# Row products of 162 columns in f32r, bias rests in f32r, and fewer semaphore waits, in an attention and mixture-of-experts kernel

**Profiler page.** The page is one execution under the profiler, slowest core; times in us unless marked ns, Lnnn a source line. Parts: engine busy times, 40 slices in busy tenths (PEclk is TensorE's granted clock), DMA queues, the critical chain, the costliest instruction groups (busy, mean ns, idle before and its releaser), DMA issues.

```text
span 83.9 us, 1388 instructions
## 1 busy us (share of the span) xinstructions
PE 79.0 (94%) x451; PEld 64.3 (77%) x451; DVE 59.0 (70%) x186; ACT 35.5 (42%) x76; POOL 21.1 (25%) x28
## 2 busy tenths in 40 slices
PE   5989899999999999999999999999999999999940
PEld 5969676986987868878887679869878588699930
DVE  0098897999699879983699869905994099179040
ACT  6005858914920476526202496327004861190000
POOL 2051609139910451060000730230002300600000
PEclk9999999999999999999999999999999999999999
DMA  0679997000000000030000000030000000300003
GB/s 28 163 225 303 344 414 308 0 4 0 8 0 0 0 0 0 8 123 6 0 0 0 0 0 0 0 125 8 0 4 0 0 0 0 125 0 8 0 6 119
DMA packets 1879, 4.89 MB, mean 58 GB/s; under 512 B 208, under 2 KB 720, under 8 KB 1744
## 3 DMA queue, kind: packets, MB, share of 16 engines
q1 hardware_dynamic: 1728, 4.52, 15.0%
q10 hardware_dynamic: 144, 0.28, 1.4%
HBM read 3.75 MB, written 1.05 MB: 57 GB/s over the span
## 4 chain that ended last, share of the span: by engine, by line
PE 85%; DMA 9%; ACT 1%; issue 1%; DVE 1%; DVEq 0%
PE ps_hid L660 8%; PE ps_hid L662 8%; PE ps_hid L661 8%; PE ps_y L714 7%; PE ps_y L717 7%; PE ps_y L715 7%; DMA w<-in_w 5%; PE ps_hid L690 4%; DMA x<-in_x 4%; PE ps_a L800 2%; PE ps_b L804 2%; PE ps_t L818 2%; PE ps_t L699 2%; PE ps_a L766 2%; PE ps_b L766 2%; PE ps_t L815 2%
## 5 line engine op out<-in xcount | busy, mean ns | idle before, releaser
L438 DVE SCALAR_TENSOR_TENSOR hid_lo<-ps_hid,unit_rest,hid_hi 128x512 fp32r<-128x512 f32 x32 | 22.5, 744 | 10.9 <-ACT hid_hi L351 10.9
L351 ACT ACTIVATE hid_hi<-ps_hid 128x512 fp32r<-128x512 f32 x32 | 16.5, 609 | 6.4 <-PE ps_hid L690 6.4
L660 PE MATMUL ps_hid<-xT_hi,w_hi 128*128 128x512 f32 x28 | 11.4, 408 | 0.0
L662 PE MATMUL ps_hid<-xT_hi,w_lo 128*128 128x512 f32 x28 | 11.0, 395 | 0.0
L661 PE MATMUL ps_hid<-xT_lo,w_hi 128*128 128x512 f32 x28 | 11.0, 394 | 0.0
L714 PE MATMUL ps_y<-hid_hi,w_hi 128*128 128x512 f32 x24 | 10.3, 428 | 0.0
L717 PE MATMUL ps_y<-hid_lo,w_hi 128*128 128x512 f32 x24 | 9.5, 397 | 0.0
L715 PE MATMUL ps_y<-hid_hi,w_lo 128*128 128x512 f32 x24 | 9.5, 396 | 0.0
L303 POOL TENSOR_TENSOR sc_lo<-sc,sc_hi 128x512 fp32r<-128x512 f32 x4 | 5.2, 1292 | 13.4 <-ACT sc_hi L378 13.4
L373 ACT ACTIVATE route<-ps_t 128x512 fp32r<-128x512 f32 x3 | 1.8, 598 | 14.2 <-PE ps_t L777 14.2
L280 POOL TENSOR_TENSOR rstd<-var_eps,minus_half 128x4 f32<-128x4 f32 x3 | 3.0, 1009 | 15.3 <-DVE var_eps L453 15.3
(11 more groups left out here) (145 smaller groups left out, 167.4 us busy)
## 6 DMA issues: line engine op xcount, KB each, us to landing
w<-in_w SPq DMA_DIRECT2D x2, 512.0 KB, 4.7
x_byT<-in_xT SPq DMA_DIRECT2D x1, 1024.0 KB, 8.8
x<-in_x SPq DMA_DIRECT2D x1, 768.0 KB, 6.9
outT_d<-outT SPq DMA_DIRECT2D x3, 256.0 KB, 2.5
early<-in_early ACTq DMA_DIRECT2D x1, 273.5 KB, 3.3
x<-in_x SPq DMA_DIRECT2D x1, 256.0 KB, 3.2
outT_d<-outT SPq DMA_DIRECT2D x2, 128.0 KB, 2.1
late<-in_late SPq DMA_DIRECT2D x1, 184.5 KB, 4.3
```

The costliest lines, as they stand in the source:

```text
L351: act.activation(hid_hi[:, b, :], hid_bank(k), ACT.Relu).then_inc(hid_hi_ready, 1)
L438: dve.scalar_tensor_tensor(hid_lo[:, b, :], hid_bank(k), unit_rest[:, b:b + 1], hid_hi[:, b, :].bitcast(F32), ALU.max, ALU.subtract).then_ ...
L660: pe.matmul(acc, w1_hi[:, w], cols(xT_hi, g), start=True, stop=False)
L662: pe.matmul(acc, w1_lo[:, w], cols(xT_hi, g), start=False, stop=False)
```

**Starting point.**

| | before |
|---|---|
| median of 3 runs | 85.25 us (85.06 to 85.45) |
| the profiled execution: its own time | 85.73 us |
| the profiled execution: span | 83.9 us |
| granted TensorE clock | 1.0 of full |
| chain that ended last | PE 85%, DMA 9%, ACT 1%, issue 1%, DVE 1% |

**Task.**

```python
def _L0_attn_ref(x, W_qkv, b_qkv):           # ALPHA = 0.99
    bs, sl, d = x.shape
    qkv = x @ W_qkv.T + b_qkv
    q, k, v = jnp.split(qkv, 3, axis=-1)
    idx = jnp.arange(sl)
    diff = (idx[:, None] - idx[None, :]).astype(jnp.float32)
    M = jnp.where(idx[:, None] >= idx[None, :], ALPHA ** diff, 0.0)
    dim_sqrt = jnp.float32(np.sqrt(d))
    scores = jnp.einsum('bqd,bkd->bqk', q, k) / dim_sqrt * M
    out = scores @ v
    return out

def _L0_ffn_ref(x, router_w, router_b, weights1, bias1, weights2, bias2):
    x_flat = x.reshape(-1, d)                 # 2048 tokens of 128
    logits = x_flat @ router_w.T + router_b   # 32 experts
    routed_idx = jnp.argmax(logits, axis=-1)
    def expert_mlp(w1, b1, w2, b2):           # 128 -> 32 -> 128
        h = jax.nn.relu(x_flat @ w1 + b1)
        return jax.nn.relu(h @ w2 + b2)
    y_all = jax.vmap(expert_mlp)(weights1, bias1, weights2, bias2)
    out_flat = y_all[routed_idx, jnp.arange(n)]
    return out_flat.reshape(b, k, d)

x = L0_attn_x                                 # 8 x 256 x 128, float32
xn = _layernorm(x, axis=-1)
x = x + _L0_attn_ref(xn, ...) + _L0_ffn_ref(xn, ...)
```

**Change tried.**

- The row products of groups 1 to 3 become three f32r products each, of 162 columns (one zero column is added), with the stationary operand from the split tokens. The row weights are split into a high part (ScalarE, in group 0) and a low part (GpSimd). Group 0 keeps its fp32 products.
- The rests of b1 go from eight fp32 products of one column to eight f32r products of two, on the high part of the second weights, and from behind the first scores to the middle of the hidden blocks of group 0.
- `row_products(1)` moves behind the second output block of group 0.
- Waits of TensorE that other waits already imply are left out, and some are joined into one.
- The bias of the scores gets a small buffer of its own (`lean_b`).

```diff
--- before.py
+++ after.py
@@ -51,7 +51,7 @@
 A_BK = A_BQ + 1
 A_K = A_BK + 1
 A_ROW = A_K + D
-A_W = A_ROW + VW
+A_W = A_ROW + VW + 1
 
 
 
@@ -112,12 +112,15 @@
         w2_hi = sb("w2_hi", [P, NB * D], F32R)
         w2_lo = sb("w2_lo", [P, NB * D], F32R)
 
-        row_w = early[:, A_ROW:A_W]
+        row_w = early[:, A_ROW:A_ROW + VW]
         row_b = late[:, L_ROW:L_DESC]
         g_hi = sb("g_hi", [P, D], F32R)
         g_lo = sb("g_lo", [P, D], F32R)
         u_col = sb("u_col", [P, 1])
+        lean_b = sb("lean_b", [P, 1])
         bqk = sb("bqk", [P, 1])
+        roww_hi = sb("roww_hi", [P, VW + 1], F32R)
+        roww_lo = sb("roww_lo", [P, VW + 1], F32R)
         ones = sb("ones", [P, P])
         minus_half = sb("minus_half", [P, NT])
         warm = sb("warm", [P, 1])
@@ -128,7 +131,7 @@
 
 
         unit_hi = sb("unit_hi", [P, NB], F32R)
-        unit_rest = sb("unit_rest", [P, NB])
+        unit_rest = sb("unit_rest", [P, NB, 2], F32R)
         rest_out = sb("rest_out", [P, 1])
         rest_back = sb("rest_back", [P, 1])
 
...
@@ -329,6 +333,8 @@
             pool.wait_ge(xn_ready, 2 * NT)
             split_w2(0)
             split_values(0)
+            pool.wait_ge(roww_hi_ready, 1)
+            pool.tensor_tensor(roww_lo[:], early[:, A_ROW:A_W], roww_hi[:].bitcast(F32), ALU.subtract).then_inc(roww_lo_ready, 1)
             split_scores(0)
             split_w2(1)
             norm_scale(2)
@@ -396,8 +402,8 @@
             act.wait_ge(xT_late_ready, 1)
             act.activation(xT_hi[:, first(1)], xk_first[1], ACT.Copy).then_inc(xT_hi_ready, 1)
             act.wait_ge(setup_mm, 2)
+            act.activation(lean_b[:], set_up_late[:, 0:1], ACT.Copy).then_inc(rowb_ready, 1)
             act.wait_ge(late_in, 16)
-            act.activation(row_b[:, D + E:VW], set_up_late[:, 0:1], ACT.Copy).then_inc(rowb_ready, 1)
             act.activation(b1_hi[:], late[:, L_B1:L_UNIT], ACT.Copy).then_inc(b1_ready, 1)
             act.activation(unit_hi[:], late[:, L_UNIT:L_W], ACT.Copy).then_inc(b1_ready, 1)
             act.activation(b2_parts[:], late[:, L_B2:L_B1], ACT.Copy).then_inc(b2_hi_ready, 1)
@@ -415,6 +421,7 @@
                 if g == 0:
                     act.activation(w2_hi[:, w2_late], w2[:, w2_late], ACT.Copy).then_inc(w2_hi_ready, 1)
                     value_hi(0)
+                    act.activation(roww_hi[:], early[:, A_ROW:A_W], ACT.Copy).then_inc(roww_hi_ready, 1)
                     act.wait_ge(rest_mm, 1)
                     act.activation(rest_out[:], ps_t[:, 0:1], ACT.Copy).then_inc(rest_ready, 1)
                     act.activation(rest_back[:], ps_t[:, 0:1], ACT.Copy, scale=-1.0).then_inc(rest_ready, 1)
...
@@ -591,7 +598,8 @@
             rank_top(0)
             dve.wait_ge(b1_ready, 2)
             build_gate()
-            dve.tensor_tensor(unit_rest[:], unit_hi[:].bitcast(F32), late[:, L_UNIT:L_W],
+            dve.tensor_tensor(unit_rest[:], unit_hi[:].bitcast(F32).unsqueeze(2).broadcast_to([P, NB, 2]),
+                              late[:, L_UNIT:L_W].unsqueeze(2).broadcast_to([P, NB, 2]),
                               ALU.subtract).then_inc(unit_ready, 1)
             dve.wait_ge(b2_hi_ready, 1)
             low = slice(E, BR)
@@ -654,8 +662,9 @@
                 w = slice(b * P, (b + 1) * P)
                 acc = hid_bank(k)
                 wait(pe, hid_lo_ready, k + 1 - RP)
-                wait(pe, xT_lo_ready, g + 2)
-                if g == 0:
+                if g > 0 and b == 0:
+                    wait(pe, xT_lo_ready, g + 2)
+                if g == 0 and b in W1_ENDS:
                     wait(pe, w1_lo_ready, pieces_for(W1_ENDS, b))
                 pe.matmul(acc, w1_hi[:, w], cols(xT_hi, g), start=True, stop=False)
                 pe.matmul(acc, w1_hi[:, w], cols(xT_lo, g), start=False, stop=False)
@@ -664,11 +673,9 @@
             def lead_hidden():
 
                 lead = [(ps_hid[b][:], slice(b * P, (b + 1) * P)) for b in range(QUAD)]
-                wait(pe, w1_hi_ready, 1)
-                wait(pe, xT_hi_ready, 2)
+
                 wait(pe, rowb_ready, 1)
                 wait(pe, g_lo_ready, 1)
-                wait(pe, u_ready, 1)
                 for acc, w in lead:
                     pe.matmul(acc, w1_hi[:, w], cols(xT_hi, 0), start=True, stop=False)
                 key_products(0)
@@ -683,8 +690,10 @@
             def quad_gates(g, q):
 
 
-                wait(pe, route_ready, g + 1)
-                wait(pe, gate_ready, 1)
+
+                if g == 0 and q == 0:
+                    wait(pe, gate_ready, 1)
+                    wait(pe, route_ready, 1)
                 for i in range(QUAD):
                     rows = slice(i * E, (i + 1) * E)
                     pe.matmul(hid_bank(g * NB + q * QUAD + i), gate[rows, q].rearrange("p e h -> p (e h)"),
@@ -692,11 +701,11 @@
 
             def rest_product():
 
+
                 wait(pe, unit_ready, 1)
-                wait(pe, w2_in, 16)
-                wait(pe, key_hi_ready, 1)
+                wait(pe, w2_hi_ready, 2)
                 for b in range(NB):
-                    part = pe.matmul(ps_t[:, 0:1], w2[:, b * D:(b + 1) * D], unit_rest[:, b:b + 1],
+                    part = pe.matmul(ps_t[:, 0:2], w2_hi[:, b * D:(b + 1) * D], unit_rest[:, b, :],
                                      start=b == 0, stop=b == NB - 1)
                 part.then_inc(rest_mm, 1)
 
@@ -705,15 +714,15 @@
                 w = slice(b * D, (b + 1) * D)
                 if b == 0:
                     wait(pe, out_ready, g)
-                    wait(pe, route_ready, g + 1)
-                    wait(pe, b2_ready, 1)
+                    if g == 0:
+                        wait(pe, b2_ready, 1)
                     pe.matmul(ps_y[:], b2_parts[:], cols(route, g), start=True, stop=False)
-                wait(pe, hid_hi_ready, k + 1)
-                if g == 0:
+
+                wait(pe, hid_lo_ready, k + 1)
+                if g == 0 and (b == 0 or b in W2_ENDS):
                     wait(pe, w2_lo_ready, pieces_for(W2_ENDS, b))
                 pe.matmul(ps_y[:], w2_hi[:, w], hid_hi[:, b, :], start=False, stop=False)
                 pe.matmul(ps_y[:], w2_lo[:, w], hid_hi[:, b, :], start=False, stop=False)
-                wait(pe, hid_lo_ready, k + 1)
                 pe.matmul(ps_y[:], w2_hi[:, w], hid_lo[:, b, :], start=False,
                           stop=b == NB - 1).then_inc(hid_used, 1)
 
@@ -723,16 +732,14 @@
                 w = slice(b * D, (b + 1) * D)
                 if b == 0:
                     wait(pe, out_ready, last)
-                    wait(pe, sc_ready, NG)
                     for h in range(2):
                         pe.matmul(last_y(h), b2_parts[:], half(route, h), start=True, stop=False)
-                wait(pe, hid_hi_ready, k + 1)
+                wait(pe, hid_lo_ready, k + 1)
                 if b < NB - 1:
                     for h, piece in enumerate(pieces):
                         pe.matmul(last_y(h), w2_hi[:, w], hid_hi[:, b, piece], start=False, stop=False)
                     for h, piece in enumerate(pieces):
                         pe.matmul(last_y(h), w2_lo[:, w], hid_hi[:, b, piece], start=False, stop=False)
-                wait(pe, hid_lo_ready, k + 1)
                 for h, piece in enumerate(pieces):
                     if b == NB - 1:
                         pe.matmul(last_y(h), w2_hi[:, w], hid_hi[:, b, piece], start=False, stop=False)
@@ -743,10 +750,11 @@
                         product.then_inc(half_mm, 1)
 
             def transpose_x(n):
-                wait(pe, key_hi_ready, n)
-                wait(pe, rest_ready, 2)
+
+                if n == 1:
+                    wait(pe, rest_ready, 2)
+                wait(pe, xn_ready, NT * (n + 1))
                 for t in range(NT):
-                    wait(pe, xn_ready, NT * n + t + 1)
                     part = pe.transpose(ps_t[:, t * P:(t + 1) * P], xn[:, t, :], ident)
                 part.then_inc(xT_mm, 1)
 
@@ -757,21 +765,35 @@
                 part.then_inc(xT_mm, 1)
 
             def row_products(n):
-                wait(pe, xT_ready, n + 1)
-                wait(pe, sc_ready, n)
+
+
+                if n == 1:
+                    wait(pe, sc_ready, 1)
+                if n == 0:
+                    wait(pe, xT_ready, 1)
+                elif n == 1:
+                    wait(pe, xT_lo_ready, 3)
+                    wait(pe, roww_lo_ready, 1)
                 for t in range(NT):
                     if n == 0 and t == HT:
                         wait(pe, xT_late_ready, 1)
-                    bank = (ps_a, ps_b)[t // 2]
-                    part = pe.matmul(bank[:, (t % 2) * SEQ:(t % 2) * SEQ + VW], xT[n % 2][:, t, :], row_w,
-                                     start=True, stop=True)
+                    start = (t % 2) * SEQ
+                    acc = (ps_a, ps_b)[t // 2][:, start:start + VW + (n > 0)]
+                    if n == 0:
```

(41 more changed lines are left out.)

**After the run.** The kernel now needs 0.85% more time.

| | before | changed |
|---|---|---|
| median | 85.22 us (85.06 to 85.45) | 86.05 us (85.94 to 86.30) |
| ratio | | 1.0085, 95% interval 1.0056 to 1.0114 |
| the profiled execution: time, span | 85.73, 83.9 us | 85.94, 84.2 us |
| TensorE instructions | 451 | 455 |

The change made the kernel slower by 0.7 to 0.8 us. That is under 1%, but the whole interval lies above 1. The two spans differ by 0.3 us only, because the first hidden product starts at 9.36 us in the profiled execution of before and at 8.79 in that of the changed kernel. Of these 0.57 us, 0.41 lie in the landing of the inputs: ScalarE's first split of the expert weights, which waits for their transfer, starts at 8.19 against 7.78 us.

The account below looks back on a forecast made before the run. The prediction took TensorE, busy 79.0 of 83.9 us, to bound the kernel, so its gains count almost in full. It summed 85.25 + 0.5 - 0.8 - 0.9 = 84.05, say 84.0 us, range 83.0 to 85.8.

Parts of the forecast that it names:

- f32r rows +0.5: Row products on TensorE: three f32r products at 0.105 us, 0.315 us a tile instead of 0.275, over 12 tiles: +0.5 us.
- f32r rests -0.8: Rests of b1 on TensorE: 16 instructions become 8, 1.68 to 0.84 us, so -0.8 us.
- waits left out -0.9: Gaps ahead of score, gate, attention and one-hot products: 1.8 us in all, half expected back, -0.9 us.
- The strongest rival named: Row products: f32r under 256 columns at the fp32 rate, 0.825 us a tile, +6.6 us, about 90.1; slower overall 0.27.
- That one did hide: Row weights: the added copy and subtraction on ScalarE (42% busy) and GpSimd (25%) should hide.
- the 0.2 us ahead of the first score product of each group: First score product takes 0.33 us, neighbours 0.12, weight loads idle on issue: 0.2 x 4 = 0.8 us, half expected back.
- The gap ahead of the gate products: Gates start 0.32 us after a product taking 0.23: 0.09 in about eight places, 0.7 us, half expected back.

**Why the prediction was wrong.**

The prediction was 84.0 us (at most 85.8), from three terms: f32r rows +0.5, f32r rests -0.8, waits left out -0.9. Measured was 86.05 us, against 85.22 before. The main cause of the loss is the f32r rows: with the rows alone put back to fp32 and to their old place the kernel took 84.57 us (ratio to before 0.9917), with them 86.05 (1.0085), so they cost about 1.4 us and turn a gain of 0.7 us into a loss of 0.8. All three terms missed, and in the same direction.

1. **What three products cost on TensorE was nearly right.** The prediction read the weight load as the pace of short products, 0.105 us each, from the one-column fp32 products of before, and so 0.315 us a tile instead of 0.275. The figure was a little small: it is the chain's 1.68 us shared among 16 instructions, while their weight loads start every 0.112 us in the same trace. The trace after has 0.111 us, 0.333 a tile, so 0.23 us more a group. The two later groups took 0.23 us each longer than in the kernel with fp32 rows. With two of the three products of each tile cut from 162 columns to 32, the kernel still took 85.98 us and a weight load still started every 0.11 us. The Trainium skill ("TensorE: Matmul & The Clock Gate", section "LDWEIGHTS (loading the stationary operand)") counts a load by its columns over 1.2 GHz, an estimate of 107 ns for 128 columns; the spacing in this trace agrees, though the profile gives 190 ns as the duration of one. The strongest rival named, an f32r product of under 256 columns at the fp32 rate (90.1 us), is ruled out by the same numbers: f32r products of 162 columns came every 0.111 us.

2. **The step that failed was taking a product's cost for the change's cost.** The prediction priced the f32r rows by TensorE's own time alone, +0.5 us, because what TensorE loses or gains was to count almost in full. The wait for their new operand, and what waits for them, it put at nothing, without a reason. An f32r product needs the split tokens; the fp32 one needed the plain copy. In the changed kernel ScalarE writes the plain copy first, then the high part, and VectorE the low part after it, which is ready at 21.87 us. TensorE started its last output product ahead of the rows at 21.04 us, and at 0.23 us for such a product it was free at about 21.27. The first row product starts at 21.98, so it stood for 0.7 us. (The low part of the row weights was ready at 20.71 us. That one did hide, as the prediction had it.) Group 1's rows therefore started 13.2 us after the first hidden product, against 12.0 with fp32 rows. The router logits on VectorE wait for them, and VectorE was idle for 0.35 us and 0.36 us ahead of its two banks of logits, where before it had none; the one-hot routes started 16.6 us after the first hidden product, 0.9 us later than with fp32 rows. That stretch alone lost 0.8 us: with only group 1's rows put back to fp32 the kernel took 85.15 us. So of what the rows cost (1.26 us in the traces, 1.4 by the times), 0.7 us is dearer products (12 tiles at 0.058 us more), and the remaining 0.6 to 0.7 us is the later start in group 0. Reordering alone, with the rows of groups 1 to 3 all in f32r, won back nearly that much (85.39 us, next point).

3. **One wait is not the whole of it.** With group 1's rows one output block further back TensorE's wait for the split was gone, and the kernel stayed at 85.92 us: TensorE now waited for VectorE ahead of the one-hot products and the seventh hidden block. With one hidden block's low part written in VectorE's idle time instead, it took 85.81 us. With both together it took 85.39 us. The wait on TensorE and the idle time on VectorE lay on two nearly equal paths, and each hid most of the gain of removing the other.

4. **The rests were halved as forecast and gave half of it.** The rests of b1 take 0.79 us instead of 1.68. But the forecast, -0.8 us, let the difference fall through to the end. The rests had filled a hole: behind the first scores TensorE now waits 0.36 us for the bank of the fifth hidden block, which VectorE's first low part sets free. Then a chain over VectorE and ScalarE (norm, masked scores, copies of the tokens) starts the split of group 1's tokens 12.4 us after the first hidden product in the kernel before, the changed one and all eight variants of it, whether their rests were f32r or fp32, so an earlier TensorE just waits for it. Where the rows were fp32, the f32r rests were worth 0.45 us (85.03 to 84.57, the waits left out in both). Beside the f32r rows, putting the rests back took 86.31 us against 86.05, in executions from 86.00 to 86.92, and 0.17 us in the traces, so how much they gave there stays open.

5. **The waits left out were worth 0.26 us, not 0.9.** With only the waits left out and the small buffer added the kernel took 85.03 us (ratio 0.9970, 0.9953 to 0.9987). The prediction took the 0.2 us ahead of the first score product of each group for the price of issuing waits. In groups 1 to 3 it was one real wait, for GpSimd's low part of the keys: in the kernel before that ends at 31.80 us in group 1 and the weight load starts at 31.87. The view of waits had it as "issue" while several waits hung on that instruction, and named GpSimd once most of them were gone, with 1.1 us in three groups as before (1.2). The Trainium skill ("Perfetto Trace Analysis", section "Identifying Dependency Chains") says that an instruction that waits for several engines may carry its further conditions in separate semaphore instructions ahead of it; that fits the changed label here. The gap ahead of the gate products, 0.32 us for 0.23, also stayed, so it isn't the waits that were removed; what it is was not tested. What did shrink lies elsewhere: ahead of the first hidden product, where five waits became two and the product starts 0.16 us sooner after the split of the weights, and among the output products, 0.10 us in each of the two middle groups.

6. **The direction.** The prediction summed gains on the engine that is busiest. TensorE is busy for 94% of the span, yet in group 0 it wasn't the only one to set the pace: between two of its products that the change left alone (first hidden product to first scores of group 1), the time was 22.55 us before, 22.29 with fp32 rows and f32r rests, and 23.00 to 23.14 in the changed kernel and four more with f32r rows in group 1. Only with VectorE's order and the place of the rows both changed did such a kernel come down to 22.41.

**What to carry to other kernels.**

Price a short matmul by the pace of its weight loads and count instructions, not columns: where here one fp32 product is two instructions paced by their columns, three f32r ones paced by their loads cost more (0.333 against 0.275 us at about 160 columns). When a product changes its operand, look up when the new operand is ready and who waits for the product, in the first stage above all, where nothing is ahead. Before you book idle time labelled "issue" as overhead, look on the other engines for an operation that ends just before it ends; and when removing a wait gains nothing, look for the second path before you drop the idea.

**What the runs showed of the hardware.**

- In a row of f32r products with full 128 x 128 weights, one comes every 0.10 to 0.11 us on average, with 2, 162 or a mix of 32 and 162 columns, and a weight load starts every 0.11 us. One of 256 columns comes every 0.117 us, one of 512 every 0.23. From 2 to 162 columns the number of columns made no difference to the pace of the loads.
- An fp32 product shows as two instructions, which at 161 columns come every 0.137 us and at 1 column every 0.105 on average, with a weight load every 0.112.
- A bf16 product of 128 columns (the one-hot routes) starts within 0.05 to 0.06 us of the one before, so it isn't held by the 0.11 us that the loads of 128 x 128 4-byte weights take here.
- With five waits ahead of it, the first hidden product started 0.21 us after the last copy that it waits for (9.15 to 9.36 us); in the kernel with only the waits left out and the small buffer added, where two are left, 0.05 us (8.77 to 8.82).
